# Attention of a vision tower kernel: natural row order, tiles entering and leaving inside one unrolled program, attention weights split in the routed blocks

## Chip, cores and metric

The kernel runs on one core of a Trainium2 chip. The metric is the device time of one execution in microseconds (us). The engines: TensorE (PE, its weight loads PEld), VectorE (DVE), ScalarE (ACT), GpSimd (POOL), SyncE (SP, which here only issues DMAs). SBUF and PSUM are the on-chip memories.

## The reference

64 images of 36 tokens (T = 2304 rows of D = 192) go through a patch embedding, a dynamic convolution, an expert layer, attention and a second expert layer, each followed by an addition and a normalisation. What the change touches, cut from the reference:

```python
h = _layernorm(h + _L0_ffn_ref(h, ...), axis=-1)      # 8 experts (top 2) and a shared one
h = _layernorm(h + _L1_attn_ref(h, ...), axis=-1)
h = _layernorm(h + _L1_ffn_ref(h, ...), axis=-1)      # 8 experts (top 2)
# _L1_attn_ref, 12 heads of 64
q, k, v = jnp.split(x @ w_qkv.T, 3, axis=-1)
q = q * jax.lax.rsqrt(jnp.linalg.norm(q, axis=1, keepdims=True) + EPS)   # k likewise
dots = jnp.einsum('bhid,bhjd->bhij', q, k)
scores = jax.nn.softmax(dots / scale[:, None, None], axis=-1)
out = jnp.einsum('bhij,bhjd->bhid', scores, v)
return out @ w_out.T + b_out
# _L1_ffn_ref
x = _layernorm(hidden_states, ln_gamma, ln_beta)
y = jax.nn.silu(x @ w1[e]) @ w2[e]                    # weighted by the gates of the top 2
return residual + out
```

## The kernel before

**Rows and tiles.** The 2304 rows lie in h[128, 18, 192] as 18 tiles of 128 rows; partition p of tile t holds row 18 p + t. Matmuls take fp16 pairs: a value is split into a high part (a ScalarE copy) and a low part (a subtract on VectorE or GpSimd). xx holds h split and transposed, its halves are xh and xl.

**The order.** build() calls the stages one after another. Each is a Block with a hand-written program for each engine, in order, tied by semaphores; a new Block starts when all engines have ended the last. `pipelined` runs several stages of work with offsets: step i does stage f on item i + a for each pair (a, f); the first and last steps are written out, the middle ones are a hardware loop.

**normalise()** works on all 18 tiles in three parts of six: statistics on VectorE, the power -0.5 on GpSimd, the scaling on VectorE and (two tiles of six) ScalarE; with split it also writes xx: split by ScalarE, VectorE and GpSimd, 4 fp16 transposes a tile on TensorE, copies out of PSUM. It is used for n1 (ahead of the first experts), n2 (ahead of attention), n3 (behind it), n4 (with gain and offset, ahead of the second experts), n5 (output). Other loads can be put beside it: the second experts' first two weights are loaded during n4, the attention weights are loaded and split at the end of n2.

**experts()**: router and ranks on VectorE, 36 scatters of rows by GpSimd into slots in DRAM, then NB = 43 routed blocks of 128 slots, in steps: rows_in and rows_hi, rows_lo for block i + 3, the first matmuls and silu for i + 2, transposes for i + 1, the second matmuls, share and send (GpSimd, L922, into sums) for i. SyncE reloads a block's rows into one of six buffers (L888, L889) after the send of the block six before. Weights are split while the shared expert (first layer) or the scatters (second layer) run. At the end three loads of sums (L903) and two adds each (L1099, L1100) on VectorE.

**attention()** takes two images (72 rows) as one pair, 32 pairs, four pairs to a group (288 rows) for q and k. Because rows lie 18 to a partition, images are first brought together by four copies (L1432). For pair n in step i: the q/k pieces of group (i + 7) / 4 (`ahead`: five matmuls into the one bank pq, then a square and a copy on ScalarE; 14 pieces in three steps, none in the fourth), their roots (every fourth step, L1393 to L1440), scaling of q and k for i + 3 (L1450, L1400, L1511), scores and softmax for i + 2 (L1318, L1457 to L1515), values (L1405, L1466) and transposed probabilities (L1414, L1477) for i + 1, the mix for i (L1418, L1482). Each engine does these in a fixed order; VectorE: scale, centre, roots, values_lo, sums, turned_lo, mixed_lo. The results go to oh, ol; when all 32 pairs are done, the 18 tiles are projected (L1362) and added to h (L1488). SyncE clears the slots meanwhile.

Of the kernel before, what the change touches and what calls it, by code (L numbers as in the profile page):

```python
# [26 lines left out]
P = 128  # L27
# [5 lines left out]
D = 192  # L33
# [406 lines left out]
def normalise(nc, z, h, tag, split=None, affine=None, out=None, room=None, beside=None):  # L440
# [7 lines left out]
    with ctx:  # L448
# [4 lines left out]
        gb, mhalf = sb("gb", [P, 2, D]), sb("mhalf", [P, 1])  # L453
# [356 lines left out]
def experts(nc, dr, x, h, xh, xl, idents, slots, sums, tag, hid, gated, shared, prepare):  # L810
# [11 lines left out]
    n2 = nm * D  # L822

# [4 lines left out]
    with ctx:  # L828
        sb, pst, sem = scope(nc, ctx, tag)
        w = sb("w", [P, ne, COLS], F16)  # L830
        wst = [sb(f"wst{u}", [P, 2 * nw + n2]) for u in range(2)]
# [23 lines left out]
        sums_in = [sem(f"sums_in{c}") for c in range(3)]  # L855

# [5 lines left out]
        def load_weights(sp, e):  # L862
            e_ = (e - shared) % ne
            sp.dma_start(wst[e % 2][:], dr[tag + "w"][e_]).then_inc(w_in[e % 2], 16)
# [7 lines left out]
        prepare(w[:].rearrange("p e c -> p (e c)")[:, 0:2 * NT * 2 * P], {"sync": first_loads})  # L872
# [7 lines left out]
        def _(sp):  # L880
            for e in range(2, ne):
                sp.wait_ge(w_split, e - 1)
                load_weights(sp, e)
# [7 lines left out]
            for n in range(R):  # L891
                load(n, n, 0)

# [7 lines left out]
            for c in range(3):  # L901
                part = slice(c * NT // 3, (c + 1) * NT // 3)
                sp.dma_start(z[:, part], sums[0:2 * T, :].rearrange("(p t a) c -> p t a c", t=NT, a=2)[:, part]).then_inc(sums_in[c], 16)  # L903

        @block.gpsimd
        def _(pool):
            nc.gpsimd.memset(ones[:], 1.0)
            for a in range(2):
                nc.gpsimd.iota(xr[:, a, :, ROW - 1:ROW].bitcast(I32), pattern=[[2, NT]], base=a, channel_multiplier=2 * NT)
# [18 lines left out]
        def _(act):  # L928
# [48 lines left out]
            pipelined(act, NB, R, (3, rows_hi), (2, silu_of(NS)), (1, hidden_hi_of(NS)))  # L977

        @block.vector
        def _(dve):  # L980
# [113 lines left out]
            pipelined(dve, NB, R, (3, rows_lo), (2, gate_of(NS)), (1, hidden_lo_of(NS)), (0, share))  # L1094
            for c in range(3):
                dve.wait_ge(sums_in[c], 16)
                part = slice(c * NT // 3, (c + 1) * NT // 3)

                ch.link(nc.vector.scalar_tensor_tensor(h[:, part, :], h[:, part, :], 1.0 if shared else 2.0, z[:, part, 0, :], ALU.mult, ALU.add))  # L1099
                ch.link(TT(h[:, part, :], h[:, part, :], z[:, part, 1, :], ALU.add))  # L1100
# [70 lines left out]
def attention_weights(nc, dr, h, w, small, prepare):  # L1171


    wqh, wql, wqb, woh, wol = w
    mask, isc, fold = small
    ctx = ExitStack()
    with ctx:
        sb, pst, sem = scope(nc, ctx, "aw_")
        wst, wost = sb("wst", [P, 2, 3 * INNER]), sb("wost", [P, NM * D])
        bout, mst = sb("bout", [P, D]), sb("mst", [2, (1 + H1 // 2) * PAIR])  # L1180
        w_in, small_in, w_hi, isc_inv = (sem(n) for n in ("w_in", "small_in", "w_hi", "isc_inv"))

        def load(sp):
            sp.dma_start(bout[:], rows(dr["at_bout"], P)).then_inc(small_in, 16)
            sp.dma_start(mst[:], dr["at_mask"]).then_inc(small_in, 16)
            sp.dma_start(isc[:], dr["at_scale"]).then_inc(small_in, 16)
            sp.dma_start(fold[:], dr["at_fold"]).then_inc(small_in, 16)
            sp.dma_start(wst[:], dr["at_wqkv"]).then_inc(w_in, 16)
            sp.dma_start(wost[:], dr["at_wout"]).then_inc(w_in, 16)

        def hi(act):
            act.wait_ge(w_in, 32)
            nc.scalar.activation(wqh[:], wst[:, 0], ACT.Copy, scale=WS)
            nc.scalar.activation(wqb[:], wst[:, 1], ACT.Copy, scale=WS)
            nc.scalar.activation(woh[:], wost[:], ACT.Copy, scale=WS).then_inc(w_hi, 1)

        def lo(dve):
            dve.wait_ge(small_in, 64)
            nc.vector.tensor_copy(mask[:], mst[:])
            nc.vector.reciprocal(isc[:], isc[:]).then_inc(isc_inv, 1)  # L1200
            dve.wait_ge(isc_inv, 1)
            nc.vector.tensor_scalar(isc[:], isc[:], 1.0 / WS, None, ALU.mult)
            dve.wait_ge(w_hi, 1)
            nc.vector.scalar_tensor_tensor(wql[:], wst[:, 0], WS, wqh[:], ALU.mult, ALU.subtract)
            nc.vector.scalar_tensor_tensor(wqb[DB:P], wst[DB:P, 1], WS, wqb[DB:P], ALU.mult, ALU.subtract)
            nc.vector.scalar_tensor_tensor(wol[:], wost[:], WS, woh[:], ALU.mult, ALU.subtract)

        def bias(pool, lo_done, lo_done_1):
            pool.wait_ge(small_in, 64)
            pool.wait_ge(lo_done, 3)  # L1210
            pool.wait_ge(lo_done_1, 3)
            nc.gpsimd.tensor_tensor(h[:], h[:], bout[:].rearrange("p (a n) -> p a n", a=1).to_broadcast([P, NT, D]), ALU.add)

        prepare(None, {"sync": load, "scalar": hi, "vector": lo, "gpsimd": bias})


def attention(nc, dr, h, xh, xl, ident, slots, fill, prepare):

# [3 lines left out]
    with ctx:  # L1225
# [5 lines left out]
        wqh, wql, wqb = (sb(n, [P, 3 * INNER], F16) for n in ("wqh", "wql", "wqb"))  # L1231
        woh, wol = sb("woh", [P, NM * D], F16), sb("wol", [P, NM * D], F16)
# [418 lines left out]
```

## Time and profile before

| | |
|---|---|
| runs of the kernel, us | 1326.65, 1327.86; median 1327.26 |
| profiled execution, us | 1328.6 |
| its span, first to last instruction, us | 1326.7 |
| TensorE matmuls busy | 907.6 us, 68% |
| VectorE busy | 822.6 us, 62% |
| ScalarE busy | 556.2 us, 42% |
| GpSimd busy | 472.3 us, 36% |
| DMA | 86.29 MB |

The profile comes from one execution; busy shares are means over stages with different limits, so they are read by stage. An idle time of an engine is named by what ended it. PEclk is the granted clock of TensorE, in parts of full speed (1 is 2.4 GHz, 0.5 is 1.2 GHz).

### The profile page before, as it was taken

The numbers are of one execution on the slowest core, as the hardware profiler recorded it, in microseconds if no ns is written. First come the engines' busy times: TensorE is split into PE (matmuls) and PEld (weight loads), VectorE is DVE, ScalarE is ACT, GpSimd is POOL, SyncE is SP. The second block draws the span as 40 slices with busy tenths as digits, with TensorE's granted clock in tenths as the row PEclk, the third lists the DMA queues.
The fourth block names the chain that finished last, engine by engine and source line by source line (L and its number), as shares of the span: only waits on it lengthen the run. The fifth ranks groups of instructions, "written<-read, shape, count | busy, mean of one in ns | idle before, by whom it ended". The sixth has DMA issues, their size and how long they took to land. (4 is left out here: it accounts for less than half of the span.)

```text
span 1326.7 us, 26018 instructions
## 1 busy us (share of the span) xinstructions
PE 907.6 (68%) x8625; PEld 648.4 (49%) x8626; DVE 822.6 (62%) x1411; ACT 556.2 (42%) x980; POOL 472.3 (36%) x405
## 2 busy tenths in 40 slices
PE   6975549348789999424778777877852006999990
PEld 6863235225556666322355455555641004777770
DVE  6967777667744454474388787889457742333335
ACT  2462200335523333144577676775204333444440
POOL 0133228437002222152565454654114381222221
PEclk9995559669989999856599898998785557999995
DMA  8406000226402222325000000000002452221114
GB/s 232 143 8 143 12 0 0 89 70 210 158 18 59 57 59 59 134 94 130 1 2 2 2 1 2 1 2 2 1 6 85 155 188 54 53 56 53 52 44 166
DMA packets 53381, 86.29 MB, mean 65 GB/s; under 512 B 18973, under 2 KB 44033, under 8 KB 50233
## 3 DMA queue, kind: packets, MB, share of 16 engines
q1 hardware_dynamic: 45440, 69.57, 17.7%
q0 software_dynamic: 7584, 15.62, 3.4%
q8 instruction: 55, 0.90, 0.3%
q14 instruction: 21, 0.17, 0.0%
q10 hardware_dynamic: 281, 0.04, 0.0%
HBM read 58.88 MB, written 25.92 MB: 64 GB/s over the span
## 5 line engine op out<-in xcount | busy, mean ns | idle before, releaser
L922 POOL DMA_INDIRECT sums<-f_ys,f_xb x86 | 82.5, 960 | 334.4 <-DVE f_ys L1090 334.4
L1080 DVE TENSOR_TENSOR f_gl<-f_pt,f_gh 128x512 f16<-128x512 f32 (+1 forms) x104 | 82.8, 796 | 118.1 <-ACT f_gh L972 118.1
L1140 PE MATMUL f_py<-f_w,f_gh 128*128 (+1 forms) x1004 | 118.9, 247 | 6.6 <-DVE h L1085 4.7
L1074 DVE SCALAR_TENSOR_TENSOR f_g<-f_ph,f_act 128x512 f32<-128x512 f32 x61 | 42.0, 689 | 97.6 <-ACT f_act L961 97.6
L916 POOL DMA_INDIRECT slots<-f_xr,f_pos x72 | 77.6, 1078 | 56.0 <-DVEq L1052 34.7
L539 ACT ACTIVATE h<-h,n_shift,n_rstd 128x192 f32<-128x192 f32 x30 | 14.8, 539 | 191.1 <-DVE n_shift L507 191.1
L1140 PEld LDWEIGHTS f_py<-f_w,f_gh 128*128 128x128 f16 x1004 | 88.2, 98 | 10.2 <-DVE f_gl L1080 4.9
L1511 POOL TENSOR_TENSOR at_qsl<-at_qs,at_qsh 128x864 f16<-128x864 f32 x32 | 58.4, 1825 | 89.5 <-ACT at_qsh L1400 79.4
L961 ACT ACTIVATE f_act<-f_ph 128x512 f32<-128x512 f32 x61 | 36.4, 597 | 122.0 <-PE f_ph L87 121.7
L1151 PE MATMUL f_pt<-ident,f_g 128*128 128x128 f32 x502 | 72.1, 273 | 12.3 <-DVE f_gl L1080 12.2
L972 ACT ACTIVATE f_gh<-f_pt 128x512 f16<-128x512 f32 (+1 forms) x104 | 71.2, 685 | 14.4 <-PE f_pt L1151 14.2
L1151 PEld LDWEIGHTS f_pt<-ident,f_g 128*128 128x128 f32 x502 | 60.4, 141 | 30.1 <-DVE f_g L1074 14.5
L1515 POOL TENSOR_TENSOR at_sm<-at_sm,at_rs 72x864 f32<-72x864 f32 x32 | 54.7, 1708 | 52.8 <-DVE at_rs L1473 52.8
L1507 POOL TENSOR_TENSOR at_ss<-at_ss,at_sq 128x288 f32<-128x288 f32 x80 | 63.5, 794 | 24.3 <-ACT at_sq L1382 18.3
L83 PE MATMUL f_ph<-f_w,f_xsh 128*128 x172 | 62.3, 362 | 10.2 <-issue 7.5
L1158 PE MATMUL f_px<-ident,f_xb 128*128 128x128 f32 x86 | 24.4, 283 | 65.7 <-DMA f_xb<-slots 63.6
L953 ACT ACTIVATE f_xsh<-f_px 128x256 f16<-128x256 f32 x86 | 33.1, 384 | 81.2 <-PE f_px L1159 81.2
L92 PE MATMUL at_pq<-at_xgh,at_wqh 128*128 (+1 forms) x87 | 27.4, 315 | 56.5 <-ACT at_qk L1383 38.5
L84 PE MATMUL f_ph<-f_w,f_xsl 128*128 x172 | 61.6, 358 | 0.0
L85 PE MATMUL f_ph<-f_w,f_xsh 128*128 x172 | 61.5, 357 | 0.0
L86 PE MATMUL f_ph<-f_w,f_xsh 128*128 x172 | 61.3, 357 | 0.0
L87 PE MATMUL f_ph<-f_w,f_xsl 128*128 x172 | 61.3, 357 | 0.0
(363 smaller groups left out, 2900.9 us busy)
## 6 DMA issues: line engine op xcount, KB each, us to landing
f_wst<-in_f_w SPq DMA_DIRECT2D x9, 1408.0 KB, 6.8
f_wst<-in_f_w SPq DMA_DIRECT2D x8, 1344.0 KB, 7.9
pp_x<-in_x SPq DMA_DIRECT2D x18, 480.0 KB, 3.5
f_xb<-slots SPq DMA_DIRECT2D x86, 96.0 KB, 1.9
f_xr<-sums SPq DMA_DIRECT2D x6, 1152.0 KB, 7.5
slots<-fill SPq DMA_DIRECT2D x10, 679.0 KB, 11.3
pp_wl<-in_tok_w SPq DMA_DIRECT2D x5, 720.0 KB, 14.6
f_xb<-slots SPq DMA_DIRECT2D x86, 33.0 KB, 1.9
```

The costliest lines, as they stand in the source:

```text
L83: nc.tensor.matmul(out, xh[:, 0], ah, start=start, stop=False)
L84: nc.tensor.matmul(out, xl[:, 0], ah, start=False, stop=False)
L85: nc.tensor.matmul(out, xh[:, 0], al, start=False, stop=False)
L86: nc.tensor.matmul(out, xh[:, 1], b, start=False, stop=False)
L87: return nc.tensor.matmul(out, xl[:, 1], b, start=False, stop=True)
L916: nc.gpsimd.indirect_dma_start(out=slots, out_offset=bass.IndirectOffsetOnAxis(ap=pos[:, a, t:t + 1], axis=0), in_=xr[:, a, t, :], in_offs ...
L922: nc.gpsimd.indirect_dma_start(out=sums, out_offset=bass.IndirectOffsetOnAxis(ap=xb[u][:, ROW + DB - 1:ROW + DB].bitcast(I32), axis=0), in ...
L972: nc.scalar.activation(gh[:, u % 2], pt[:].rearrange("p (m q) -> p m q", m=nm), ACT.Copy).then_inc(gh_done, 1)
L1080: TT(gl[:, u % 2], pt[:].rearrange("p (m q) -> p m q", m=nm), gh[:, u % 2], ALU.subtract).then_inc(gl_done, 1)
L1140: ins = nc.tensor.matmul(py[:, 0:D], a[:, v, k, :], w[:, e, o + k * D:o + (k + 1) * D], start=(j == 0 and k == 0), stop=(j == 2 and k == n ...
L1151: ins = nc.tensor.transpose(pt[:, k * P:(k + 1) * P], g[v][:, k * P:(k + 1) * P], ident[:])
L1507: nc.gpsimd.tensor_tensor(to, to, sq[k % NM - 1][:], ALU.add).then_inc(sq_used, 1)
```

## The change

Four things, in one.

1. *Row order.* During the first routed blocks h is stored to DRAM (hx) and loaded again in the order t p, so that from attention on partition p of tile t holds row 128 t + p. A pair of images is then 72 neighbouring rows: the copies L1432 go, xx is used as it lies, the mask is set for it. sums, the slots' row numbers of the second experts and the output follow the order.
2. *Entering.* The two adds of the first experts and n2 move into attention, by groups of three tiles (ENTER: steps -15, -12, -8, 1, 5, 9): sums loaded by SyncE, add_in and, a step on, norm_in on VectorE, the power, the low part of the split and the output bias on GpSimd, split_in and the unload of each tile on ScalarE.
3. *Leaving.* Once the pairs that make up tile t are mixed (LEAVE: steps 2, 4, 6, 8, 9, 11, 13, 15, 16, 18, 20, 22, 24, 25, 27, 29, 31, 32), the tile is projected, added, normalised twice (n3 and n4 as one scale each of the same statistics, with gain and offset on GpSimd), split, transposed and unloaded over four steps. n3 and n4 go. oh and ol hold nine tiles in place of 18. The whole of attention is written out, without a hardware loop.
4. *Weights.* Loads of the attention weights are issued by SyncE at the start of the first routed blocks, into the room of scattered rows; ScalarE and VectorE split them in step 38 of these blocks. The second experts' first weights are now loaded at the start of their own Block.

```diff
@@ experts: SyncE
             for n in range(R):
                 load(n, n, 0)
+            if regroup is not None:
+                sp.wait_ge(y_out, NS + 1)
+                sp.dma_start(regroup.rearrange("(p t) d -> p t d", t=NT), h[:]).then_inc(h_out, 16)
+                later["sync"](sp, spare)
+                sp.wait_ge(h_out, 16)
+                sp.dma_start(h[:], regroup.rearrange("(t p) d -> p t d", p=P)).then_inc(h_back, 16)
@@ experts: ScalarE, VectorE (later["vector"]) alike
+            def spare_turn(n, u, q):
+                if later is not None and type(n) is int and n == NB - 5:
+                    later["scalar"](act, spare)
@@ experts: VectorE; no adds where regroup is given
-            for c in range(3):
+            for c in range(3 if regroup is None else 0):
@@ attention: TensorE
+            def turn_out(t):
+                pe.wait_ge(e_lo, t + 1)
+                turn_rows(t, turn_no[1, t], esh[:, t % 2], esl[:, t % 2])
+            every(ahead(0), of_pair(2, scores), entering_tile(turn_in), leaving(3, turn_out), ahead(1), leaving(0, project), values(0),
+                  ahead(2), values(1), ahead(3), of_pair(1, turn), ahead(4), of_pair(0, mix))
@@ attention: ScalarE
+            def first_norm(t):
+                act.wait_ge(e_scaled, t + 1)
+                nc.scalar.activation(h[:, t, :], h[:, t, :], ACT.Identity, scale=rstd[:, 0, t:t + 1], bias=shift[:, t:t + 1])
+            every(ahead(0), entering_tile(unload), leaving(3, lambda t: unload(t, turn_no[1, t])), ahead(1), of_pair(7, roots),
+                  of_pair(3, scaled_hi), ahead(2), of_pair(1, values_hi), ahead(3), of_pair(2, exponentials), of_pair(1, turned_hi),
+                  ahead(4), of_pair(0, mixed_hi), entering(2, split_in), leaving(1, first_norm), leaving(2, split_out))
@@ attention: VectorE
+            def add_out(t):
+                dve.wait_ge(p_done, t + 1)
+                dve.wait_ge(g_bias, t // TG + 1)
+                nc.vector.scalar_tensor_tensor(h[:, t, :], po[:, 0:D], 1.0 / WS, h[:, t, :], ALU.mult, ALU.add).then_inc(p_out, 1)
...
+            def norm_out(t):
+                dve.wait_ge(e_inv, t + 1)
+                nc.vector.scalar_tensor_tensor(shift[:, t:t + 1], mv[:, t, 0:1], -1.0, rstd[:, 0, t:t + 1], ALU.mult, ALU.mult)
+                nc.vector.tensor_scalar(h2[:, t, :], h[:, t, :], mv[:, t, 0:1], rstd[:, 1, t:t + 1], ALU.subtract, ALU.mult).then_inc(e_scaled, 1)
+            every(of_pair(3, scale), of_pair(2, centre), of_pair(7, roots), of_pair(1, values_lo), leaving(0, add_out), of_pair(2, total),
+                  of_pair(1, turned_lo), of_pair(0, mixed_lo), entering(0, add_in), entering(1, norm_in), leaving(1, norm_out))
@@ attention: GpSimd
+            every(of_pair(3, scaled_lo), of_pair(7, ahead), of_pair(2, probabilities), entering(0, power_in), entering(2, split_in),
+                  leaving(0, power_out), leaving(1, gains), leaving(2, split_out))
@@ build
-        attention(nc, dr, h, xh, xl, ident, slots, fill, ahead("n2_", h, h))
         h2 = stack.enter_context(nc.sbuf_tensor("h2", [P, NT, D], F32))
-        normalise(nc, h, h, "n3_")
+        attention(nc, dr, h, h2, xx, ident, ident16, slots, sums, fill, at_w)
```

How the instructions stand in a row. On SyncE, at the start of the first routed blocks (f_xb: a block's rows; hx: the copy in DRAM; f_xr: the room that the attention weights are loaded into), the last first-load and what follows it, of the changed kernel:

```order
L895 DMA f_xb<-slots 128x66
L901 DMA hx<-h 128x3456
L1223 DMA f_xr<-in_at_wqkv 128x4608
L1224 DMA f_xr<-in_at_wout 128x1152
L1225 DMA room<-in_at_bout 128x192
L1226 DMA f_xr<-in_at_mask 2x504
L1227 DMA at_isc<-in_at_scale 128x6
L1228 DMA room<-in_at_fold 128x128
L1230 DMA room<-in_f_gamma 128x192
L1230 DMA room<-in_f_beta 128x192
L904 DMA h<-hx 128x18x192
```

Ten DMAs, with the store of h first and its load last, stand ahead of the first reload of a block's rows, where none stood.

On VectorE, behind the share of block 38 (f_ys), in the changed kernel; before, L1242 to L1249 stood in n2, as L1199 to L1206:

```order
L1109 TENSOR_SCALAR f_ys<-f_py,f_xb 128x192
L1242 CAST at_mask<-f_xr 2x504
L1243 RECIPROCAL at_isc<-at_isc 128x6
L1245 TENSOR_SCALAR at_isc<-at_isc 128x6
L1247 SCALAR_TENSOR_TENSOR room<-f_xr,room 128x2304
L1248 SCALAR_TENSOR_TENSOR room<-f_xr,room 64x2304
L1249 SCALAR_TENSOR_TENSOR room<-f_xr,room 128x1152
L1085 TENSOR_TENSOR f_xsl<-f_px,f_xsh 128x256
```

The three subtracts stand ahead of the low part of block 42's rows.

On ScalarE, the end of a step of the pairs and the start of the next, before (at_oh: the mix's high part; at_sq, at_qk: a q/k piece; at_qsh: scaled q and k; at_vh: values):

```order
L1418 ACTIVATE at_oh<-at_po 128x108x4
L1376 REGISTER_ALU
L1380 REGISTER_ALU
L1382 ACTIVATE at_sq<-at_pq 128x288
L1383 ACTIVATE at_qk<-at_pq,at_isc 128x288
L1376 REGISTER_ALU
L1380 REGISTER_ALU
L1382 ACTIVATE at_ss<-at_pq 128x288
L1383 ACTIVATE at_qk<-at_pq 128x288
L1398 REGISTER_ALU
L1400 ACTIVATE at_qsh<-at_qs 128x864
```

And in the changed kernel, behind a step in which a tile had its norm:

```order
L1553 ACTIVATE at_oh<-at_po 128x6x72
L1569 ACTIVATE h<-h,at_shift,at_rstd 128x192
L1513 ACTIVATE at_sq<-at_pq 128x288
L1514 ACTIVATE at_qk<-at_pq 128x288
L1513 ACTIVATE at_sq<-at_pq 128x288
L1514 ACTIVATE at_qk<-at_pq 128x288
L1531 ACTIVATE at_qsh<-at_qs 128x864
L1516 ACTIVATE at_ss<-at_pq 128x288
L1536 ACTIVATE at_vh<-at_pv 72x768
```

The tile's first norm (L1569) stands between the mix and the first q/k piece of the next step, and the register instructions of the loop are gone.

## Rows read from the trace of the kernel before

**Rows 1.** Windows: stretch, length, busy us (instructions) of PE, PEld, DVE, ACT, POOL, PEclk, DMA share, GB/s

```profile
550.00:609.00 59.00, 7.75 (x72) 7.34 (x72) 39.29 (x83) 17.82 (x27) 20.46 (x12) 0.55 0.34 127
...
641.00:877.00 236.00, 182.67 (x2607) 122.73 (x2602) 189.33 (x218) 167.81 (x298) 131.87 (x108) 0.90 0.01 2
```

**Rows 2.** Timeline from experts to attention: start, us, engine, line, what, [idle before]

```profile
550.43 0.96 POOL L922 DMA_INDIRECT sums<-f_ys,f_xb  x1 [1.04 <-DVE f_ys L1090]
552.78 1.28 SPq L903 DMA_DIRECT2D f_xr<-sums  x3
...
568.48 1.66 DVE L498 BATCH_NORM_STATS2 n_st<-h 128x6 f32<-128x192 f32 x6 [1.84 <-PEq L1524]
...
589.77 7.49 POOL L1212 TENSOR_TENSOR h<-h,aw_bout 128x3456 f32<-128x3456 f32 x1
...
593.86 3.67 DVE L1199 CAST at_mask<-aw_mst 2x504 bf16<-2x504 f32 x1
...
604.36 1.36 DVE L1206 SCALAR_TENSOR_TENSOR at_wol<-aw_wost,at_woh 128x1152 f16<-128x1152 f32 x1
...
609.35 0.42 PE L92 MATMUL at_pq<-at_xgh,at_wqh 128*128 128x288 f16 x1 [15.87 <-DVE at_xgl L1432]
```

**Rows 3.** Groups by line: line, engine, what, count, busy us, mean ns, idle before

```profile
L509 DVE TENSOR_SCALAR h<-h,n_mv,n_rstd 128x192 f32<-128x192 f32 x60 | 19.9, 395 | 0.0
...
L539 ACT ACTIVATE h<-h,n_shift,n_rstd 128x192 f32<-128x192 f32 x30 | 14.8, 539 | 191.1 <-DVE n_shift L507 191.1
...
L578 POOL TENSOR_TENSOR n_rstd<-n_rstd,n_mhalf 128x6 f32<-128x6 f32 x15 | 21.0, 1401 | 21.9 <-DVE n_rstd L504 21.9
...
L583 POOL TENSOR_TENSOR n_room<-h,n_room 128x384 f16<-128x384 f32 x6 | 7.7, 1298 | 4.8 <-ACT n_room L547 4.8
```

**Rows 4.** Waits of VectorE from 700 to 932: total us, times, longest

```profile
DVE at_vl L1466 <- ACT at_vh L1405: 10.7, 16, 1.0
```

**Rows 5.** Timeline: VectorE's maxima a group of four pairs apart; TensorE at a loop end

```profile
674.07 1.04 DVE L1457 TENSOR_REDUCE at_mx<-at_pss 72x12 f32<-72x864 f32 x1
...
711.26 1.04 DVE L1457 TENSOR_REDUCE at_mx<-at_pss 72x12 f32<-72x864 f32 x1
...
818.49 0.93 PE L1314 MATMUL at_pss<-at_mask 2*72 2x432 bf16 x2 [4.30 <-issue]
```

**Rows 6.** Lines: duration ns min/median/max, first and last start us, form (L922: first experts)

```profile
L922 POOL DMA_INDIRECT sums<-f_ys,f_xb x43: 962/962/962, 386.1 to 550.4; - x43
...
L1457 DVE TENSOR_REDUCE at_mx<-at_pss x32: 1040/1043/1054, 641.2 to 932.5; 72x12 f32<-72x864 f32 x32
...
L1362 PE MATMUL at_pv<-at_woh,at_oh x108: 246/246/368, 945.7 to 977.5; 128*128 128x192 f16 x108
```

**Rows 7.** Timeline of one step of the pairs, ScalarE and VectorE

```profile
796.53 0.41 ACT L1382 ACTIVATE at_sq<-at_pq 128x288 f32<-128x288 f32 x1 [0.54 <-PE at_pq L96]
...
796.79 1.92 DVE L1450 TENSOR_TENSOR at_qs<-at_qk,at_ss 128x432 f32<-128x432 f32 x2
...
799.08 0.93 ACT L1400 ACTIVATE at_qsh<-at_qs 128x864 f16<-128x864 f32 x1
...
801.73 0.95 DVE L1466 SCALAR_TENSOR_TENSOR at_vl<-at_pv,at_vh 72x768 f16<-72x768 f32 x1 [0.96 <-ACT at_vh L1405]
...
806.02 2.01 DVE L1450 TENSOR_TENSOR at_qs<-at_qk,at_ss 128x432 f32<-128x432 f32 x2
```

**Rows 8.** DMA issues: what, queue, count, KB each, median us from issue to landing

```profile
f_wst<-in_f_w SPq DMA_DIRECT2D x8, 1344.0 KB, 7.9
...
out_h<-h SPq DMA_DIRECT2D x3, 576.0 KB, 3.0
```

**Rows 9.** Timeline: a reloaded block's first transpose; logits and first row load, second experts

```profile
396.72 0.27 PE L1158 MATMUL f_px<-ident,f_xb 128*128 128x128 f32 x1
...
1032.38 0.30 DVE L1003 TENSOR_SCALAR f_lg<-f_ph 128x144 f32<-128x144 f32 x1
...
1100.82 0.33 SPq L888 DMA_DIRECT2D f_xb<-slots  x1
```

More of the change, by code:

```diff
@@ L1208, in bias @@
[L1208 to L1217, printed above, removed]
+            nc.vector.scalar_tensor_tensor(self.wql, a, WS, self.wqh, ALU.mult, ALU.subtract)
@@ L1224, in attention @@
+            nc.vector.scalar_tensor_tensor(self.wqb[DB:P], b[DB:P], WS, self.wqb[DB:P], ALU.mult, ALU.subtract)
+            nc.vector.scalar_tensor_tensor(self.wol, o, WS, self.woh, ALU.mult, ALU.subtract)
+        return {"sync": sync, "scalar": hi, "vector": lo}
+def attention(nc, dr, h, h2, xx, ident, ident16, slots, sums, fill, w):
     ctx = ExitStack()
@@ L1267, in attention, with tiles_of, turned_in, every @@
         over = lambda a: a[:].rearrange("p (n a) -> p n a", a=1).to_broadcast([PAIR, H1, PAIR])
+        group = lambda k: slice(k * TG, (k + 1) * TG)
+        ENTER = (-15, -12, -8, 1, 5, 9)
+        LEAVE = [-(-P * (t + 1) // PAIR) for t in range(NT)]
+        LAST = LEAVE[-1] + 4
+        turns = sorted([(ENTER[t // TG] + 3 + t % TG, 0, t) for t in range(NT)] + [(LEAVE[t] + 3, 1, t) for t in range(NT)])
+        turn_no = {(kind, t): n for n, (_, kind, t) in enumerate(turns)}
+        EARLY = 3 * TG
+        early = (po[:], pt[:, 1], pss[:, 1], pv[:, 1])
+        def tiles_of(n):
+            return -(-n // P)
+        def turned_in(n):
+            if n < EARLY:
+                return early[n % 4].bitcast(F16)[:, 0:4 * P].rearrange("p (s f) -> p s f", s=2)
+            return pv[:].rearrange("p a n -> p (a n)").bitcast(F16).rearrange("p (a n) -> p a n", a=2)[:, :, 2 * HALF:2 * HALF + 2 * P]
+        def every(*stages):
+            for i in range(ENTER[0], LAST):
+                for f in stages:
+                    f(i)
+        def of_pair(a, f):
+            def step(i):
+                if 0 <= i + a < PAIRS:
+                    f(i + a, (i + a) % (2 * GP), (i + a) // (2 * GP))
+            return step
+        def entering(after, f):
+            def step(i):
+                if i - after in ENTER:
+                    f(ENTER.index(i - after))
+            return step
+        def entering_tile(f):
+            def step(i):
+                for t in range(NT):
+                    if i == ENTER[t // TG] + 3 + t % TG:
+                        f(t, turn_no[0, t])
+            return step
+        def leaving(after, f):
+            def step(i):
+                if i - after in LEAVE:
+                    f(LEAVE.index(i - after))
+            return step
         def use_of(u, place):
@@ L1281, in _ @@
         def _(sp):
+            z = sums[0:2 * T, :].rearrange("(t p a) c -> p t a c", p=P, a=2)
+            for k in range(NT // TG):
+                if k >= 2:
+                    sp.wait_ge(z_used, k - 1)
+                sp.dma_start(zin[k % 2][:], z[:, group(k)]).then_inc(z_in[k % 2], 16)
             clear_slots(sp, slots, fill, filled)
@@ L1293, in step @@
                         return
+                    if k == 0:
+                        pe.wait_ge(x_out, max(turn_no[0, t] for t in range(tiles_of((g + 1) * GT))) + 1)
                     to = bank_of(n, k)
@@ L1330, in step @@
                         ins.then_inc(v_done, 1)
-                return (1, step)
+                return of_pair(1, step)
             def turn(n, u, q):
@@ L1345, in mix @@
                 pe.wait_ge(o_lo, n + 1)
+                if n >= LEAVE[0]:
+                    pe.wait_ge(p_out, sum(i <= n for i in LEAVE))
                 for hd in range(H1):
```

285 lines of the change are left out of this document (198 added, 87 removed).

## Prediction

> **What bounds the kernel now.** I read the busy time by stage first, then the timeline where the kernel passes from the first expert layer to attention and from there to the second expert layer, and last the timeline of a few pairs. The stages run one after another. From the last send of the first expert layer (550.43) to the first q/k matmul of attention (609.35) lie 58.9 us [rows 2] in which TensorE is busy for 7.75 [rows 1]: two adds, a normalisation with its split and transposes, the split of the attention weights, a reordering copy. From the first output projection at 945.7 [rows 6] to the logits of the second expert layer at 1032.38 [rows 9] lie another 87. Between them stand 32 pairs of images: the first maximum starts at 641.2, the last at 932.5 [rows 6], 9.4 us a pair. There no engine is full (TensorE 77% and ScalarE 71% of 641 to 877 [rows 1]). VectorE waits, briefly and often, for ScalarE's split of the values (10.7 us, 16 times, 1.0 at most) [rows 4], and ScalarE waits for VectorE's scaled q and k. So the pairs are bound by a round trip through VectorE, ScalarE and TensorE in program order, not by one engine's sum. I count against this profiled span of 1326.7 us; its execution took 1328.6, the runs' median is 1327.26, so I take differences over one to one.
>
> **The way in (gain 34.8).** After the change two groups of three tiles must be in before the first q/k matmul. In us after 550.43: SyncE sees the last send at 2.35, the change of block costs 1.84 (both as now [rows 2]). The sums of one group, 576 KB, take 3.8: 576 KB of output land in 3.0, 1344 KB of weights in 7.9 [rows 8], and I stay near the first. That is 8.0. Two adds of 576 elements (half of 1.36 each, by the 1152-element row [rows 2]) and the statistics (0.28 each [rows 2], with the small ones 1.4) end at 10.8. GpSimd's power 1.35, three normalisations at 0.37 [rows 3]: 13.3. Group 1 follows: ScalarE's split 0.9 (by 0.93 for 864 elements [rows 7]), GpSimd's two subtracts 1.8 (by 1.30 for 384 [rows 3]) and its bias 1.25 (3/18 of 7.49 [rows 2]) hold the next power until 17.3; with 1.35, 1.1, 0.9 and 1.8 again it is 22.4, and two turned tiles 1.7: 24.1 in place of 58.9. Bounds 21 to 30.
>
> **Weights split in the routed blocks (loss 10).** The same casts and subtracts that now take from 593.86 to 605.7 [rows 2], 11.7 us without the wait for GpSimd, stand in VectorE's and ScalarE's order after block 38. VectorE waits for all of ScalarE's part first. TensorE has one block left to do, 3.9 us (42 spacings from 386.1 to 550.4 [rows 6]), and idles some 7.7; I add 2.3 because in a stretch of such gaps its granted clock is near the lower of its two levels (0.55 from 550 to 609 [rows 1]). This part is moved, not hidden: 8 to 14.
>
> **Regrouping through DRAM (loss 0.5).** SyncE now issues a store of h, eight loads and, once the store has landed, a load of h ahead of the first reload of a block's rows. The queue is free from about 371; 6.5 MB at the pace of the big weight loads (two of 1344 KB in 7.9 [rows 8]) need 19 us or some more and end near 393. The reloaded rows are first used at 396.72 [rows 9]. It just fits: 0 to 4.
>
> **The first group of pairs (loss 4).** GpSimd's subtracts and bias of group 2 (3.1 us) fall between its sums of squares, and TensorE stands at the transpose of tile 6 until they are done. 2 to 6.
>
> **The pairs (loss 59).** The unrolled program has no loop end, at which TensorE now stands 4.30 us [rows 5], twice: gain 8. Against it, a leaving tile adds on VectorE 1.15 us right after the values' split and 0.45 at a step's end; on ScalarE 0.54 (first norm [rows 3]), 0.55 (split) and 0.6 (unload); on TensorE 1.87 (31.8 us for 17 tiles [rows 6]) and four transposes; on GpSimd 1.35, 1.3 and 0.8. I put them into the step of [rows 7]. Now, counted from the start of VectorE's scale (796.79): ScalarE drains the first q/k piece before it (796.53), splits q and k at 2.3 (799.08), VectorE gets the split values at 4.9 (801.73) and ends the step at 9.2 (806.02). In the changed order ScalarE's first norm stands ahead of that drain and waits for VectorE's end of step. From that end: first norm 0.55; drain 1.25; TensorE's next piece, which gets the one PSUM bank only then, 1.9; projection 3.8; values and a third piece 5.95; ScalarE's split 6.9; VectorE's split 7.75, the new work 8.9, sum and subtracts 11.6. In the step after, TensorE's transposes of the leaving tile wait for GpSimd, which does a power (1.35) before the subtract (0.8): ready 2.4 after VectorE's end, values at 6.8, end of step at 11.6 again. A step with the q/k roots, where VectorE is full now, goes from 10.4 to about 12; one with only a first norm ahead of it takes 10; one with both delays 13. A round of four steps costs 10.0 + 13.0 + 11.6 + 12.0 = 46.6 where now it costs 37.2 (674.07 to 711.26 [rows 5]). 23 such steps, 5.75 rounds: 54. The last seven have no q/k pieces left, VectorE alone counts: 5. Three groups enter inside the pairs; VectorE's 3.9 mostly go into its new waits, ScalarE's four operations don't: 8. Sum 54 + 5 + 8 - 8 = 59. Lower bound, nothing but VectorE's own work: 17 x 1.6 + 3 x 3.9 less its present waits (some 12) and the loop ends, 8: 19. Upper bound, the entering work in full and 13 us for each step: 75. I take 59, nearer the upper, because the present waits show the round trip to be without slack.
>
> **The way out (gain 57.0).** From 945.7: 2 for tile 16 in the last step, the projection of tile 17 at the lower clock 3.2, add and statistics 1.3, power 1.35, norm 0.5, gains 1.3, splits 0.6 and 0.8, transposes 0.5, unload 0.6, signals 0.6: 958.5; block change 1.84. The second expert layer asks for its first weights only here; issued 1.3 later, landed 7.9 after that [rows 8]. ScalarE's split 2.7 (2688 elements, by 0.93 for 864), VectorE's 3.2 (by 1.36 for 1152): logits at 975.4, now at 1032.38. From there to the first rows of a block it is 68.4 (to 1100.82 [rows 9]), GpSimd's scatters, not moved: 1043.8 in place of 1100.8. Weights landing in 5 would give 3 more.
>
> **Smaller pieces (loss 3).** The last reads of the sums come in runs of 1536 bytes instead of 9216, the output in 768 instead of 4608: 1 to 6.
>
> **Sum.** -34.8 + 10 + 0.5 + 4 + 59 - 57.0 + 3 = -15.3: 1312 us.
>
> **A rule that speaks against the change.** GpSimd gets some 60 us of new work beside VectorE. In the trace a cast of 504 elements on VectorE took 3.67 us and ended, as GpSimd's add of 7.49 us did, at 597 [rows 2]. By the Trainium skill, SBUF — State Buffer, section Who interferes with whom, a VectorE instruction with two SBUF inputs is blocked for the whole of a GpSimd instruction that reads SBUF; the trace agrees in kind, though that cast has one input. As a mechanism of this kernel: the two scalings of q and k took 1.92 us beside a GpSimd multiply [rows 7], and 864 elements would be 1.02 by the 1152-element row. If half of the 32 pairs were newly blocked by 0.9, and 17 norms by 0.5, it is 22 more. I keep it as a rival.
>
> **Rivals.** *The round trip gives way.* If ScalarE and TensorE, idle a quarter of the time, run ahead, only VectorE's sum counts: pairs +20, 1273 us. For it: after a step with roots ScalarE waits for VectorE, not the reverse. Against it: the first norm ties ScalarE to VectorE's end of step. *GpSimd in VectorE's way*: +22, 1334. *Slower: instruction supply.* The 4.30 us at a loop end show what a missing stretch of program costs TensorE. If straight program missed as well, in one pair of two, 16 x 4.3 = 69 give 1381; from ten such stands on (42 us) the change is slower by 2%. Against it: where the present program is already straight, ahead of and behind the loop, TensorE has no such stand. *The change does less than it says*: the weight split is moved, not hidden; that is in the sum.
>
> **How the numbers follow.** Forecast 0.50, its own range 1298 to 1326. Round trip gives way 0.32, 1260 to 1295. GpSimd in the way 0.10. Instruction supply 0.08. A measurement of this kernel can tell about 2% from no change: faster is under 1300.7, slower over 1353.8. Faster is the second case and 0.03 of the first, 0.35; slower the last, 0.08; the rest 0.57. The range 1268 to 1338 leaves out about 0.1 on each side, the best of the second case and the last case.
>
> **What would show it.** Right: first q/k matmul near 585, first maximum near 621; rounds of four pairs at 45 to 49 us, ScalarE's first norm waiting for VectorE and VectorE 2 to 4 us for the values' split; a hole of 7 to 8 us in TensorE ahead of the last three routed blocks; 13 us from the last projection's start to the next layer's. Wrong: rounds under 41, or stands of TensorE named as issue.

## The result, and the profile after

| | before | changed |
|---|---|---|
| median of the runs, us | 1327.26 | 1384.22 |
| profiled execution / its span, us | 1328.6 / 1326.7 | 1382.2 / 1380.4 |
| ratio, 95% interval | | 1.0434 (1.0404 to 1.0464) |

The change makes the kernel 4.3% slower; 1312 us was forecast, with 1338 as the upper end. The two spans differ by 53.7 us. Four marks cut that difference: the last send of the first experts, the first q/k matmul, the first and the last maximum of VectorE, and the logits of the second experts.

First the way in. Timeline of the changed kernel (start, us, engine, line, what, idle before) from the last sends on; the 38th send of 43 stands first:

```profile
537.78 0.96 POOL L937 DMA_INDIRECT sums<-f_ys,f_xb  x1 [2.85 <-DVE f_ys L1109]
...
546.20 2.56 DVE L1247 SCALAR_TENSOR_TENSOR room<-f_xr,room 128x2304 f16<-128x2304 f32 x1 [3.33 <-ACT room L1237]
...
553.17 0.60 PE L83 MATMUL f_ph<-f_w,f_xsh 128*128 x1 [7.98 <-DVE f_xsl L1085]
...
564.88 0.95 POOL L937 DMA_INDIRECT sums<-f_ys,f_xb  x1 [1.08 <-DVE f_ys L1109]
573.95 0.92 SPq L1386 DMA_DIRECT2D at_zin<-sums  x2
574.33 0.10 POOL L1682 MEMSET at_mhalf<- 128x1 f32 x1 [8.50 <-POOLq L1741]
...
577.96 0.76 DVE L1641 TENSOR_TENSOR h<-h,at_zin 128x576 f32<-128x576 f32 x1 [3.52 <-DMA at_zin<-sums]
...
593.39 0.45 PE L92 MATMUL at_pq<-xx,room 128*128 128x288 f16 x1
```

The last send is 14.5 us later than before (550.43 [rows 2]). TensorE's hole is there as forecast: 7.98 us ahead of the last routed blocks. From the send to SyncE's first load lie 9.1 us, where I had counted 4.2. What stands there is GpSimd's end of block, in the rows of line 829 (duration min/median/max in ns, first and last start in us), and the same rows in the kernel before (line 828):

```profile
L829 POOLq DRAIN  x2: 7698/7706/7715, 564.7 to 1347.0; - x2
```

```profile
L828 POOLq DRAIN  x2: 7705/7710/7715, 550.2 to 1295.8; - x2
...
L828 DVEq DRAIN  x2: 19/22/24, 566.9 to 1312.1; - x2
```

GpSimd's queue takes 7.7 us to drain behind the last indirect DMA, in both kernels. Before, the drain ended at 557.9, beside the loads and adds of the sums, with which VectorE came to its own end of block at 566.9. Those are now behind the end of the block, and the drain stands alone on the path.

Then the pairs. Row of VectorE's maximum in the changed kernel, first and last start:

```profile
L1611 DVE TENSOR_REDUCE at_mx<-at_pss x32: 1041/1043/1055, 629.9 to 1028.8; 72x12 f32<-72x864 f32 x32
```

From first to last maximum it is 398.9 us, 12.9 a pair, where it was 291.3 [rows 6]. The waits in the changed kernel from 655 to 1000 (who waits, for whom, us, times, longest):

```profile
DVE at_vl L1620 <- ACT at_vh L1536: 76.5, 18, 6.7
...
ACT xx L1564 <- PE at_pv L1472: 43.8, 18, 4.3
...
ACT h L1569 <- DVE h L1672: 29.7, 13, 4.9
...
PE at_pv L1472 <- POOL at_esl L1731: 26.5, 12, 4.1
...
PE at_po L1459 <- DVE h L1662: 17.8, 7, 4.7
```

VectorE's wait for the split of the values has grown from 10.7 us in the 232 us of [rows 4] (16.3 from 655 to 932) to 76.5 in these 345. The windows of the same kernel, the stretch from first to last maximum (us, busy us of PE, PEld, DVE, ACT and POOL, granted clock, DMA share, GB/s):

```profile
630.00:1029.00 399.00, 285.65 (x3667) 203.86 (x3666) 276.58 (x422) 231.84 (x422) 222.49 (x212) 0.80 0.06 14
```

VectorE has 276.6 us of work in 399, 69%, and TensorE 285.7, 72%; before it was 80% and 77% [rows 1]. The work of no engine binds the pairs, even less than before.

How one step goes, in the timeline of the changed kernel around 900, from the start of VectorE's scaling (L1604). It is step 18, one of the fullest: a tile has had its norm just before it, another is transposed, a third projected.

```profile
892.39 1.51 DVE L1604 TENSOR_TENSOR at_qs<-at_qk,at_ss 128x432 f32<-128x432 f32 x2
892.50 0.55 ACT L1569 ACTIVATE h<-h,at_shift,at_rstd 128x192 f32<-128x192 f32 x1 [2.00 <-DVE h L1672]
892.55 0.88 POOL L1724 TENSOR_TENSOR h<-h,room 128x192 f32<-128x192 f32 x1 [0.39 <-DVE h L1672]
...
894.81 0.30 POOL L1731 TENSOR_TENSOR at_esl<-h,at_esh 128x64 f16<-128x64 f32 x1
...
895.16 0.40 PE L1472 MATMUL at_pv<-ident,at_esh 128*128 128x128 f16 x2 [3.00 <-POOL at_esl L1731]
...
895.81 0.60 ACT L1564 ACTIVATE xx<-at_pv 128x512 f16<-128x512 f16 x1 [1.68 <-PE at_pv L1472]
...
896.77 1.17 PE L1492 MATMUL at_po<-room,at_oh 128*128 128x192 f16 x6
...
897.61 0.93 ACT L1531 ACTIVATE at_qsh<-at_qs 128x864 f16<-128x864 f32 x1
898.61 1.82 POOL L1698 TENSOR_TENSOR at_qsl<-at_qs,at_qsh 128x864 f16<-128x864 f32 x1 [3.50 <-ACT at_qsh L1531]
...
901.36 0.81 ACT L1536 ACTIVATE at_vh<-at_pv 72x768 f16<-72x768 f32 x1
...
902.20 0.95 DVE L1620 SCALAR_TENSOR_TENSOR at_vl<-at_pv,at_vh 72x768 f16<-72x768 f32 x1 [6.25 <-ACT at_vh L1536]
...
904.20 1.04 DVE L1625 TENSOR_REDUCE at_rs<-at_sm 72x12 f32<-72x864 f32 x1
...
905.58 1.63 POOL L1702 TENSOR_TENSOR at_sm<-at_sm,at_rs 72x864 f32<-72x864 f32 x1
...
906.84 1.35 DVE L1604 TENSOR_TENSOR at_qs<-at_qk,at_ss 128x432 f32<-128x432 f32 x2
907.16 1.07 POOL L1720 TENSOR_TENSOR at_rstd<-at_rstd,at_mhalf 128x2 f32<-128x2 f32 x1
...
908.72 0.30 POOL L1731 TENSOR_TENSOR at_esl<-h,at_esh 128x64 f16<-128x64 f32 x1
```

Read it as a ring. ScalarE has stood 2.0 us for VectorE's norm ahead of its own (L1569), the tie that the prediction named first. GpSimd ends the low part of a leaving tile (L1731) at 895.1; in this step it first had the gains of the next tile to do (L1724), which waited for the same norm of VectorE. TensorE has stood 3.0 us for it, behind the scores of its step, and now transposes. ScalarE has stood 1.7 us for the transposes, because the unload (L1564) comes ahead of the split of the scaled q and k (L1531); GpSimd in turn stands 3.5 us for that split. TensorE projects another tile (L1492) ahead of the values. So the values are split at 901.4, VectorE has stood 6.25 us, its sums (L1625) come late, and GpSimd's probabilities wait for these sums, with the power and the next low part (L1731, 908.7) queued behind them. The ring has closed after 13.9 us (894.81 to 908.72).

Last the way out, in the timeline of the changed kernel: the last projection, the start of the second experts, their logits:

```profile
1055.04 1.04 PE L1492 MATMUL at_po<-room,at_oh 128*128 128x192 f16 x6
...
1068.34 0.35 SPq L870 DMA_DIRECT2D f_rst<-in_f_router  x1
...
1081.88 0.30 DVE L1022 TENSOR_SCALAR f_lg<-f_ph 128x144 f32<-128x144 f32 x1
```

From the last maximum to the logits it is 53.1 us, where it was 99.9 [rows 6, 9].

### The profile page after: what moved, and what is told of

Its sections match the earlier page's. It is cut to its first block and busy times, and to the rows that moved or that the text cites. A ratio compares the mean times of both kernels' runs of the same rounds, so it can differ in the third digit from the quotient of the medians.

```text
span 1380.4 us, 25388 instructions
## 1 busy us (share of the span) xinstructions
PE 940.6 (68%) x8625; PEld 670.8 (49%) x8626; DVE 795.2 (58%) x1389; ACT 570.5 (41%) x1028; POOL 523.1 (38%) x495
## 3 DMA queue, kind: packets, MB, share of 16 engines
q1 hardware_dynamic: 53712, 73.11, 17.9%
## 5 line engine op out<-in xcount | busy, mean ns | idle before, releaser
L1620 DVE SCALAR_TENSOR_TENSOR at_vl<-at_pv,at_vh 72x768 f16<-72x768 f32 x32 | 30.1, 939 | 100.7 <-ACT at_vh L1536 100.7
L83 PE MATMUL f_ph<-f_w,f_xsh 128*128 x172 | 63.6, 370 | 18.5 <-DVE f_xsl L1085 9.0
L1694 POOL TENSOR_TENSOR at_ss<-at_ss,at_sq 128x288 f32<-128x288 f32 x80 | 63.4, 792 | 26.1 <-ACT at_sq L1513 20.4
L85 PE MATMUL f_ph<-f_w,f_xsh 128*128 x172 | 62.8, 365 | 0.0
L86 PE MATMUL f_ph<-f_w,f_xsh 128*128 x172 | 62.5, 363 | 0.0
L1163 PE MATMUL f_py<-f_w,f_gl 128*128 (+1 forms) x502 | 58.8, 247 | 0.0
```

The source lines that it names most:

```text
L83: nc.tensor.matmul(out, xh[:, 0], ah, start=start, stop=False)
L85: nc.tensor.matmul(out, xh[:, 0], al, start=False, stop=False)
L86: nc.tensor.matmul(out, xh[:, 1], b, start=False, stop=False)
L1163: ins = nc.tensor.matmul(py[:, 0:D], a[:, v, k, :], w[:, e, o + k * D:o + (k + 1) * D], start=(j == 0 and k == 0), stop=(j == 2 and k == n ...
L1694: nc.gpsimd.tensor_tensor(to, to, sq[k % NM - 1][:], ALU.add).then_inc(sq_used, 1)
```

## The experiments

All runs were compared with runs of the kernel before on the same chip (medians 1328.3 to 1328.9 us). In no_leave work is left out, so its time is not that of a complete kernel. "First to last maximum" is the length of the pairs, from the row of VectorE's maximum of each profile. The time up to the first maximum is the same work in the changed kernel, norm_late, turn_late, both and add_early, and yet that maximum starts between 626.5 and 629.9 us; so a difference of 3 us or so between two whole times says little, and the length of the pairs says more.

| run | us | ratio, 95% interval | first to last maximum |
|---|---|---|---|
| before | 1327.26 | 1 | 291.3 |
| unroll | 1322.82 | 0.9966 (0.9953 to 0.998) | 284.3 |
| changed | 1384.22 | 1.0434 (1.0404 to 1.0464) | 398.9 |
| no_leave | 1264.58 | 0.9529 (0.9489 to 0.9568) | 307.2 |
| norm_late | 1368.32 | 1.0312 (1.0293 to 1.0331) | 387.9 |
| turn_late | 1346.50 | 1.0142 (1.0121 to 1.0163) | 371.9 |
| both | 1318.19 | 0.9923 (0.9901 to 0.9944) | 348.6 |
| add_early | 1308.40 | 0.9841 (0.9808 to 0.9873) | 335.8 |
| decoupled | 1317.02 | 0.9911 (0.9881 to 0.994) | 343.4 |
| spread | 1370.80 | 1.0307 (1.0272 to 1.0343) | 402.6 |
| best | 1296.78 | 0.978 (0.9747 to 0.9814) | 333.3 |
| norm_mid | 1301.27 | 0.9789 (0.9764 to 0.9814) | 336.0 |
| unload_after | 1317.18 | 0.9927 (0.9901 to 0.9953) | 356.5 |
| loose_spread | 1304.60 | 0.9822 (0.9788 to 0.9856) | 343.9 |

**Is it the unrolled program?** The kernel before, its four attention loops written out:

```diff
-            pipelined(pe, PAIRS, 2 * GP, ahead(0), ...
+            straight(pe, PAIRS, 2 * GP, ahead(0), ...
```

> The kernel before, its attention pairs written out instead of looped, nothing else. If missing instructions make straight program slow (the rival instruction supply), 16 stands of TensorE of 4.3 us or so appear between the first and the last maximum and the time rises to 1360 to 1390 us. If the pairs of the changed kernel are slow for another reason, only the two stands at the loop ends (4.36 and 4.30 us) go, and the time falls by about 8 us, to 1319.

TensorE's waits from 655 to 925 held two stands named as issue before, those at the loop ends:

```profile
PE at_pss L1314 <- issue: 8.7, 2, 4.4
```

Written out, they hold none; the three largest are:

```profile
PE at_pq L92 <- ACT at_qk L1390: 24.9, 23, 2.5
PE at_pq L1313 <- POOL at_ss L1514: 15.1, 7, 2.4
PE at_pss L1321 <- POOL at_qsl L1518: 7.2, 5, 2.2
```

The pairs are 7.0 us shorter (8 forecast) and the kernel about 5. The rival of the instruction supply is refuted: written out, the same pairs run faster.

**What do the leaving tiles cost in all?** The changed kernel without any of their work, and so without the waits of TensorE's mix and ScalarE's high part for their projection:

```diff
             def step(i):
-                if i - after in LEAVE:
-                    f(LEAVE.index(i - after))
+                pass
```

> The changed kernel with everything left out that a leaving tile needs (projection, add, norms, gains, split, transposes, unload), the tiles' entering as it is; the second experts then work on other data, and the time from the last pair on is not to be compared. From first to last maximum: 290 to 305 us if the leaving tiles make nearly all of the 108 us by which the pairs grew, the entering ones under 15; 320 or more if the entering ones or the change of row order hold a large part.

The pairs take 307.2 us, a little more than the 290 to 305 of the first expectation. So of the growth by 107.6, the missing loop ends give back 7.0, entering tiles and row order together take 22.9 (307.2 - 284.3), where I had 8 for the entering tiles, and leaving tiles take 91.7 (398.9 - 307.2), where I had 59. The entering part is above what was expected; the leaving part is the large one. In this run VectorE's wait for the values is no longer among the large ones.

**Which tie?** Two runs move one thing each and a third moves both, without taking any work away.

```diff
-leaving(3, turn_out)      # TensorE; ScalarE's unload alike
+leaving(4, turn_out)
```

> The changed kernel with the transposes and the unload of a leaving tile one step later (LEAVE + 4). Theory A, the low part that GpSimd makes last in its step holds TensorE's transposes at the head of the next step, and with them ScalarE's unload, which stands ahead of the split of q and k: the 26.5 us that TensorE waits for GpSimd's low part and the 43.8 us that ScalarE waits for these transposes go, the pairs (398.9 us from first to last maximum) lose 35 to 50 us, the time is 1335 to 1350. Theory B, ScalarE's first norm at the end of a step is what ties the engines: under 12 us gained, 1372 or more. Theory D, the amount of added work: under 8 us.

```diff
-leaving(1, first_norm), leaving(2, split_out))      # ScalarE
+leaving(2, first_norm), leaving(2, split_out))
```

> The changed kernel with ScalarE's first norm of a leaving tile one step later (at LEAVE + 2, where VectorE's part is long done). Theory A: ScalarE then waits for the transposes instead, which hang on GpSimd: 0 to 12 us gained, 1372 to 1384. Theory B: the 29.7 us of its waits go and the pairs with them, 25 to 45 us, 1340 to 1359. Theory D: under 8 us.

> Both moves. If A and B each hold a part, this gains more than the sum: 50 to 70 us, 1314 to 1334, with the pairs at 330 to 350 us from first to last maximum. If the amount of work decides (D), 1370 or more.

Later transposes gave 37.7 us, the later norm 15.9, both together 66.0, 12.4 more than the sum: the two ties lie in one ring, and with one of them open the other still holds part of it. Within the pairs it is 27.0, 11.0 and 50.3 us, 12.3 more than the sum. So the later transposes gave the time that theory A expected, but less of it in the pairs than its 35 to 50 us; from the last maximum to the logits it is 46.5 us where it was 53.1. The later norm fell between the two expectations (0 to 12, 25 to 45), nearer the first. In the run with only the transposes later, ScalarE's wait for them is less than half, while its wait for VectorE ahead of the first norm stays:

```profile
DVE at_vl L1620 <- ACT at_vh L1536: 59.9, 19, 6.8
...
ACT h L1569 <- DVE h L1672: 31.6, 14, 4.9
...
ACT xx L1564 <- PE at_pv L1472: 18.7, 13, 3.9
```

In the run with only the norm later the wait moves to the transposes instead, 54.5 us after 43.8:

```profile
ACT xx L1564 <- PE at_pv L1472: 54.5, 21, 6.1
...
PE at_pv L1472 <- POOL at_esl L1731: 30.9, 13, 5.3
```

Theory A, GpSimd's late low part, holds the larger piece, and theory B, the one I had put first in the prediction, a real but smaller one. Theory D, the amount of work, is refuted as the main cause of the growth: with the same work the kernel is 66 us faster and the pairs are 50.3 of 107.6 us shorter.

A third tie, on top of both: VectorE's add of the projected tile stood behind the low part of the values, and TensorE's mix waits for that add.

```diff
-of_pair(7, roots), of_pair(1, values_lo), leaving(0, add_out), of_pair(2, total),      # VectorE
+of_pair(7, roots), leaving(0, add_out), of_pair(1, values_lo), of_pair(2, total),
```

> Both moves, and VectorE's add of the projected tile with its statistics ahead of the low part of the values instead of behind it. TensorE's mix waits 21.7 us for that add in the run with both moves. If that wait is on the path, 8 to 20 us less than with both moves: 1298 to 1310. If the add only takes the place of VectorE's wait for the values and the mix waits for the values' low part instead, 0 to 3 us.

It gave 9.8 us, at the lower end of what was expected, and 12.8 within the pairs. VectorE's wait for the values, from 655 to 960, is about as small as before (10.7 [rows 4]), after 31.6 in the run with both moves:

```profile
DVE at_vl L1620 <- ACT at_vh L1536: 10.5, 12, 2.2
```

**Two moves that looked right and lost.**

```diff
-leaving(0, add_out), of_pair(1, values_lo),      # VectorE; leaving(1, norm_out) last
+leaving(0, add_out), leaving(1, norm_out), of_pair(1, values_lo),
-of_pair(2, probabilities), entering(0, power_in), entering(2, split_in),      # GpSimd
-leaving(0, power_out), leaving(1, gains), leaving(2, split_out)
+leaving(0, power_out), leaving(1, gains), leaving(3, split_out),
+of_pair(2, probabilities), entering(0, power_in), entering(2, split_in)
```

> As the last, and the norm of a leaving tile (VectorE) in the middle of the step beside the add; on GpSimd the power, the gains and the low part (a step later) ahead of the probabilities, where it waits 49.5 us for VectorE's sums, instead of behind them. If GpSimd's tail still delays the low part of the scaled q and k, 8 to 20 us less than the last. If VectorE's own work is the bound by now (its pairs are then over 90% busy), 0 to 4 us.

It is 8.6 us slower than add_early. GpSimd's waits from 655 to 960, first in add_early, then in decoupled:

```profile
POOL at_qsl L1698 <- ACT at_qsh L1531: 25.6, 17, 3.6
```

```profile
POOL at_qsl L1698 <- ACT at_qsh L1531: 45.6, 19, 6.1
...
POOL at_rstd L1720 <- DVE at_rstd L1667: 12.8, 7, 3.1
```

It now stands for the variances ahead of the power, 12.8 us, and longer for the split of q and k. The idle time ahead of the probabilities was not free to fill: what was put there has its own wait, and the probabilities queue behind it. This run changes VectorE's order too, so a second one keeps GpSimd's.

> As best, with VectorE's norm of a leaving tile beside its add, in the middle of the step, and GpSimd's order left as it is. The run with both of these orders changed was 8.6 us slower than the one without. If it was GpSimd's order (the power, for which it waits 12.8 us, ahead of the probabilities) that cost them, this is within 4 us of best or up to 8 under it; if it was the norm in the middle of VectorE's step, 5 to 10 us over it, 1302 to 1307.

That is 4.5 us over best (the run that adds up what paid, below), between the two expectations. In the profiles the pairs are 2.7 us longer than best's (336.0 and 333.3), and the first maximum already comes 3.2 us later (621.4 and 618.2), ahead of anything that differs. Decoupled's pairs are 7.6 us longer than add_early's. So the norm in the middle of VectorE's step holds about a third of the loss; that GpSimd's order holds the rest is argued, as no run has that order alone.

```diff
-leaving(4, unload), ahead(1), of_pair(7, roots), of_pair(3, scaled_hi), ahead(2)      # ScalarE
+ahead(1), of_pair(7, roots), of_pair(3, scaled_hi), leaving(4, unload), ahead(2)
```

> As best, with ScalarE's unload of a leaving tile behind the split of the scaled q and k instead of ahead of it. ScalarE waits 21.8 us for the transposes ahead of the unloads there. If that wait still delays the split, 5 to 15 us less than best. If VectorE's own work is the bound of the pairs (276.7 of 323 us busy with the three moves), or the values wait for the unload instead, within 5 us of best.

It missed both expectations: 20.4 us slower than best. TensorE now stands ahead of the values, from 655 to 940:

```profile
PE at_pv L83 <- ACT xx L1564: 22.8, 12, 4.1
```

The transposes use the bank of the values, so the values wait for the unload. A wait of ScalarE was exchanged for one of TensorE at a point where TensorE has more behind it.

**The weights.** One part a step, ScalarE in steps 36 to 38, VectorE in 37 to 39:

```diff
-type(n) is int and n == NB - 5:
-    later["scalar"](act, spare)
+type(n) is int and NB - 7 <= n < NB - 4:
+    later["scalar"](act, spare, n - NB + 7)      # VectorE: NB - 6 to NB - 4
```

> The changed kernel with the split of the attention weights cut into three: ScalarE makes one high part in each of the steps 36 to 38 of the routed blocks, VectorE one low part in each of the steps 37 to 39, behind their own work of the step. If the idle times of the two engines in a step of 3.9 us hold these 1.2 to 2.6 us, TensorE's hole of 8 us goes: 8 to 11 us less, 1373 to 1376, and the pairs stay as they are. If the amount of work counts and not its bunching, 0 to 4 us.

13.4 us less, more than the 8 to 11 expected; between the two profiles it is 9.9. The hole is gone (no stand of TensorE's matmuls over 0.72 us is left from 535 to 553), the last send comes 12.0 us earlier, at 552.92, and the pairs are 3.7 us longer. In the timeline of that run the sends show something else:

```profile
534.70 2.55 DVE L1249 SCALAR_TENSOR_TENSOR room<-f_xr,room 128x2304 f16<-128x2304 f32 x1
534.96 3.12 POOL L937 DMA_INDIRECT sums<-f_ys,f_xb  x1 [2.89 <-DVE f_ys L1109]
...
539.85 2.56 DVE L1249 SCALAR_TENSOR_TENSOR room<-f_xr,room 64x2304 f16<-64x2304 f32 x1
540.62 2.63 POOL L937 DMA_INDIRECT sums<-f_ys,f_xb  x1 [2.54 <-DVE f_ys L1109]
```

GpSimd's send, 0.96 us elsewhere, took 3.12 and 2.63 where it met VectorE's subtract of 2304 elements, and ended 0.83 us behind the subtract's end. It cost nothing here: GpSimd stood idle again ahead of the next send (2.54 us in the last row).

**The sum of what paid.** Later transposes, later norm, early add, weights spread:

> The changed kernel with the three moves that paid (transposes and unload at LEAVE + 4, first norm at LEAVE + 2, VectorE's add ahead of the values) and the weights split in three steps. The weights' 13.4 us and the moves' 75.8 us lie in different stages and should add: 1384.2 - 13.4 - 75.8 = 1295, 2.5% under the kernel before. If the earlier start of the pairs is given back inside them, 1308.

1296.78 us: 1.8 over the sum of the parts, 6.3% under the changed kernel and 2.2% under the kernel before (1.9 to 2.5% by the interval, so that it is faster is clear, but not that it is by 2%). This is the fastest complete version. Its window from first to last maximum:

```profile
618.00:951.50 333.50, 261.66 (x3670) 188.90 (x3667) 281.27 (x422) 230.73 (x421) 222.01 (x211) 0.87 0.07 16
```

VectorE is 84% busy, 281 of 333.5 us, after 69% in the changed kernel and 80% before [rows 1]. The pairs are still 42 us longer than before; whether VectorE's work or what is left of the ring holds them was not tested.

> As the last, with the three groups that enter inside the pairs begun a step earlier and their GpSimd work ahead of the probabilities (TensorE's transposes where they were), and with the weights split in three steps. The weights give what they give alone, 8 to 11 us; the entering work 3 to 8 us if it holds TensorE's transposes as the leaving work did (8.4 us of waits in three stands), else nothing. With the others as expected: 1255 to 1285.

Against decoupled, on which it builds, it is 12.4 us less, which is about the weights' share; with the pairs at 343.9 us after 343.4, the entering groups' earlier start gave nothing. The 1255 to 1285 hung on a gain of decoupled that did not come.

## Why the prediction was wrong

Term by term, in us, from the marks above:

| term | forecast | measured |
|---|---|---|
| last send: regrouping and weights | +10.5 | +14.5 |
| last send to first q/k matmul | -34.8 | -30.4 (28.5 in place of 58.9) |
| first group | +4 | +4.7 |
| first to last maximum | +59 | +107.6 |
| last maximum to logits | -57.0 | -46.8 |
| behind the logits | +3 | +4.2 |
| sum | -15.3 | +53.7 |

- **The pairs** are the step that failed. That they are bound by a round trip without slack, and that leaving tiles lengthen it, was right: it was forecast as a loss. The size was wrong: 91.7 us for the leaving tiles where the sum had 59 (54 + 5), and 22.9 for the entering ones with the row order where it had 8. Two things were mispriced. First, I made ScalarE's norm, waiting for VectorE's end of step, the main tie, and the runs give it 15.9 us (11.0 in the pairs); GpSimd's low part, with TensorE's transposes and ScalarE's unload queued behind it, gives 37.7 (27.0). I had priced the wait of TensorE ("ready 2.4 after VectorE's end", which the timeline above shows as 2.7 at 892.39 and 2.2 at 906.84) but of the unload, which stands ahead of the split of q and k on ScalarE, I had only the 0.6 us that it takes and not its wait for the transposes (43.8 us in all). Second, the round of four steps, forecast at 46.6 us with 45 to 49 as the sign of being right, took 58.9, 61.2, 52.4, 54.0, 49.9 and 47.7 us, from the maximum at 693.98 to the one at 1018.10. In six of these 24 steps a tile is transposed and another projected, a case that my list of steps didn't have; they took 13.9 to 17.9 us, and the step shown is one of them: the values were split 9.0 us after VectorE's end of step (892.39 to 901.36), not 6.8. The three rounds in which groups also enter took 172.5 us and the three without 151.6, in line with the 22.9 of no_leave, though three steps of the last round have no q/k pieces left and account for a part of it. Which wait of the entering work costs it stays open. VectorE's wait was forecast as 2 to 4 us; it is 4.3 on average and goes up to 6.7.
- **The upper bound** of 75 for the pairs was none. It was my own step model at its worst value, not a row, and it doesn't come out of its own words: 23 steps of 13 us where they take 9.3 are 85, with the entering work's 11.7 and less the loop ends' 8 it is 89. The range, up to 1338, held little beyond it.
- **The way in** was forecast as 24.1 us and took 28.5. The difference is the drain of GpSimd's queue: 4.9 us between last send and first load beyond my 4.2. Without it my sum of load, adds, norms and splits, 24.1, is within 1 us of the measured 23.6.
- **Weights in the routed blocks**: forecast 10, measured 10.8, the growth of the delay from the 38th send (537.78, and 534.10 before: 3.7) to the last (14.5). The hole of 7 to 8 us was 7.98.
- **Regrouping**: forecast 0.5 within 0 to 4, measured 3.7. The reload of h landed after 16.5 us, and the fourth send came 8.2 us after the third, where 4 is usual. No run has the regrouping alone, so the 3.7 is read from the sends and not tested.
- **The way out**: from the last projection (1055.04) to the next layer's first DMA 13.3 us, forecast 13; to the logits 26.8, forecast 27.7. What failed is ahead of it: the last projection came 26.2 us after the last maximum, not 15, since the last tiles go through the same ring: with both moves it is 43.9 us from the last maximum to the logits, where the changed kernel has 53.1 and the forecast 42.9.
- **Rivals.** The round trip giving way (1273) was wrong: moves that only shift its waits changed the time by 66 us. Instruction supply, the only slower case I had (0.08, 1381), comes near the measured time by accident: its mechanism is refuted by unroll. By the Trainium skill, Runtime: NRT & Kernel Launch, section Instruction fetch mechanics, straight program is prefetched in sequence; the trace agrees, with no stand of TensorE's matmuls named as issue in the unrolled pairs. GpSimd in VectorE's way did not slow the pairs: the scalings of q and k take 781 ns on average from 700 to 1000, and took 827 before (700 to 900), and the norms of the leaving tiles take 0.37 us each (L1672).
- **Not separated**: TensorE's matmuls of the pairs were busy 24 us longer in the changed kernel than in best, at a lower granted clock (last section). How much of the pairs' growth that made was not tested.

## What to carry to other kernels

In a hand-ordered pipeline bound by a round trip, work added to several engines can cost far more than its duration, by the place of its waits. For each new instruction write down what it waits for and what is queued behind it on its engine. Where a step hands over from an engine's tail to another engine's head, leave a whole step between: here a change of two offsets, without a microsecond less of work, was worth 66 us. Idle time in front of a wait is not a free slot for work that has a wait of its own (decoupled), and a wait taken from one engine can come back on another with more behind it (unload_after). An upper bound must come from rows, or be left wide.

## What the runs showed of the hardware

- GpSimd's queue drained for 7.7 us at a Block's end behind an indirect DMA, in the profiles of the kernel before, the changed one, spread, best and no_leave alike; at the end of attention's Block, where GpSimd issues no DMA, it is 0.04 us. Before, VectorE's work went on for 9 us beyond the drain's end and hid it; in the changed kernel it cost 4.9 of a gap of 9.1 us.
- GpSimd's 0.96 us indirect DMA took 3.12 and 2.63 us beside VectorE subtracts with two SBUF inputs of 2304 elements, and 1.30 beside one of 1152, in spread and in best alike. By the Trainium skill, SBUF — State Buffer, section Who interferes with whom, a VectorE instruction with two SBUF inputs contends with a GpSimd instruction that reads SBUF, over ports that one of them holds exclusively; the trace agrees, and shows it for a DMA issue of GpSimd whose row numbers lie in SBUF.
- The same matmuls cost TensorE more in the changed kernel than in best: 285.7 us busy for 3667 instructions at a granted clock of 0.80, and 261.7 for 3670 at 0.87, with TensorE busy 72% and 78% of the stretch.
